# Router logits kept in PSUM until a group is routed, and the variance fed to ScalarE's logarithm with epsilon as its bias

**Trace summary.** One profiled execution on the slowest core, in us unless ns is written; L12 is line 12 of the kernel. 1 busy time (PEld: TensorE's weight loads), 2 busy tenths in 40 slices (PEclk: granted clock), 3 DMA queues, 4 the chain that ended last, 5 costly groups with the idle time before them and its releaser, 6 DMA issues.

```text
span 578.0 us, 14761 instructions
## 1 busy us (share of the span) xinstructions
PE 379.8 (66%) x4184; PEld 337.1 (58%) x4185; DVE 464.3 (80%) x1092; ACT 305.3 (53%) x658; POOL 314.8 (54%) x344
## 2 busy tenths in 40 slices
PE   3550557761877718428999999999999999700000
PEld 3350546650766617317989999998989889600000
DVE  4669888888888898666888888899999999786424
ACT  1441557981898817417667776677666666400000
POOL 3258100001777727777777200778860887788672
PEclk9955777875788958758999999999999999955555
DMA  3499002543558522513755443556553555453231
GB/s 107 146 344 341 2 1 65 154 140 92 157 164 237 168 51 87 166 50 91 143 142 145 109 100 93 143 141 136 139 127 93 131 132 138 114 161 112 64 86 54
DMA packets 129664, 73.19 MB, mean 127 GB/s; under 512 B 53728, under 2 KB 122976, under 8 KB 129376
## 3 DMA queue, kind: packets, MB, share of 16 engines
q1 hardware_dynamic: 121440, 56.02, 35.0%
q0 software_dynamic: 8192, 16.79, 11.0%
HBM read 21.75 MB, written 34.90 MB: 98 GB/s over the span
## 4 chain that ended last, share of the span: by engine, by line
PE 38%; DVE 26%; POOL 16%; issue 10%; ACT 4%; DMA 3%; DVEq 2%; SPq 0%; ACTq 0%; POOLq 0%
PE psA L1131 16%; POOL ROW L490 16%; PE psA L1119 8%; PE psV L1119 4%; PE psH L1119 4%; DVE ATT L734 3%; PE psH L1029 2%; DVE X L803 2%; DMA X<-in_x 2%; DVE stats L677 2%; DVE stats L810 2%; DVE w_bound L913 2%; ACT HH L577 1%; ACT ATT L571 1%; DVE HL L796 1%
## 5 line engine op out<-in xcount | busy, mean ns | idle before, releaser
L490 POOL DMA_INDIRECT ROW<-slot_out,POS x128 | 150.0, 1172 | 93.5 <-DMA slot_out<-VP 54.6
L479 POOL DMA_INDIRECT slot_rows<-ROW,POS x128 | 131.5, 1027 | 115.1 <-DVE EXPT L888 76.7
L1131 PE MATMUL psA<-WST,ATT 128*128 x2040 | 139.0, 221 | 2.1 <-DVE VP L957 1.6
L1131 PEld LDWEIGHTS psA<-WST,ATT 128*128 128x128 f16 x2040 | 124.9, 98 | 12.4 <-issue 3.7
L948 DVE SCALAR_TENSOR_TENSOR ATT<-ATT,f_scales 128x1024 f16<-128x1024 f32 x85 | 109.2, 1284 | 3.0
L632 ACT ACTIVATE ATT<-psA,b1T,f_scales 128x256 f32<-128x256 f32 x172 | 83.1, 564 | 35.7 <-PE psA L1119 35.7
L946 DVE TENSOR_SCALAR ATT<-ATT,f_scales 128x1024 f16<-128x1024 f32 x85 | 65.3, 768 | 21.9 <-ACT ATT L632 21.2
L1119 PE MATMUL psA<-WT,WST 128*128 128x256 f16 x516 | 65.7, 279 | 5.7 <-DVE RT L876 3.7
L632 ACT ACTIVATE ATT<-psV,b1T,f_scales 128x256 f32<-128x256 f32 x84 | 42.9, 561 | 36.9 <-PE psH L1119 35.2
L1119 PEld LDWEIGHTS psA<-WT,WST 128*128 x516 | 48.5, 99 | 13.5 <-issue 6.2
L1029 PE MATMUL psH<-ident,ATT 128*128 128x128 f32 x64 | 14.2, 360 | 57.1 <-DVE ATT L734 57.1
(11 more groups left out here) (199 smaller groups left out, 696.4 us busy)
## 6 DMA issues: line engine op xcount, KB each, us to landing
slot_out<-VP SPq DMA_DIRECT2D x85, 128.0 KB
slot_rows<-zero SPq DMA_DIRECT2D x8, 1024.0 KB, 7.2
X<-in_x SPq DMA_DIRECT2D x8, 512.0 KB, 7.4
WST<-in_W SPq DMA_DIRECT2D x2, 2048.0 KB, 11.8
WST<-WT SPq DMA_DIRECT2D x16, 256.0 KB, 2.3
out<-X SPq DMA_DIRECT2D x16, 256.0 KB, 2.4
slot_rows<-zero SPq DMA_DIRECT2D x3, 896.0 KB, 4.8
slot_rows<-ROW,POS POOLq DMA_INDIRECT x128
```

The source lines that it names most:

```text
L479: nc.gpsimd.indirect_dma_start(xg[g], bass.IndirectOffsetOnAxis(ap=POS[:, k * TILES + t:k * TILES + t + 1], axis=0), ROW[:, t * 2 * D:(t + ...
L490: nc.gpsimd.indirect_dma_start(YG[:, o:o + D], None, yg[g], bass.IndirectOffsetOnAxis(ap=POS[:, i:i + 1], axis=0)).then_inc(gathered[c % 2 ...
L1131: last = mm(psD[k % 2][:, h * D:(h + 1) * D], a[:, k % 2, i:i + TOK], W2S[:, ds(e * 2 * FF + b * FF + m * D, D)], start=(m == 0 and c == 0 ...
```

**Old kernel.**

| what | value |
|---|---|
| time, median of 3 | 580.17 us (579.09 to 580.22) |
| the profiled execution's own time | 579.69 us |
| its span | 578.0 us |
| VectorE (DVE) busy | 464.3 us, 80% |
| TensorE (PE) busy | 379.8 us, 66% |
| ScalarE (ACT) busy | 305.3 us, 53% |
| GpSimd (POOL) busy | 314.8 us, 54% |
| 100 to 183 us (attention with weight split), of 83.0: DVE, ACT, PE | 70.78, 61.37, 54.30 us |
| 262 to 505 us (experts), of 243.0: PE, DVE | 237.38, 218.99 us |
| 505 to 578 us (gather and mix), of 73.0: POOL, DVE | 48.71, 38.73 us |

**Task.**

```python
h = _layernorm(x) * (1 + ca) + sa
x = x + ga * attention(h)            # causal linear attention, blended with a memory
h = _layernorm(x) * (1 + cb) + sb    # _layernorm: (x - m) / sqrt(v + 1e-5)
...
gate = jax.nn.softmax(flat_x @ w_gate.T, axis=-1)      # 8 logits per token
topk_scores, topk_idx = jax.lax.top_k(gate, TOP_K)     # TOP_K = 2
cw = (jax.nn.one_hot(topk_idx, N_EXPERTS) * topk_scores[..., None]).sum(axis=1)
h = jax.nn.gelu(jnp.einsum('td,edh->teh', flat_x, W1) + b1, approximate=False)
y = jnp.einsum('teh,ehd->ted', h, W2) + b2
out = jnp.einsum('ted,te->td', y, cw)
x = x + gb * out
```

**Patch.** The group's logits stay in the PSUM tile psQK, columns 256 and up (at most 192 columns), and routing reads them there. The scaled copy to SBUF (LGT) and its semaphores go; the scale is applied in the exponential of routing. TensorE's logit matmuls get an output offset that depends on the pair. VectorE no longer adds epsilon to the variance: ScalarE's logarithm reads the variance with a bias tile `tiny` holding epsilon, and VectorE's Newton step adds epsilon itself, still in three instructions.

```diff
-                    nc.scalar.activation(rstd2[:, 1, :], rstd2[:, 0, :], ACT.Ln).then_inc(ln2_ln, 1)
+                    nc.scalar.activation(rstd2[:, 1, :], meanvar2[:, :, 1], ACT.Ln, bias=tiny[:]).then_inc(ln2_ln, 1)
...
-                nc.scalar.activation(RT[:, 1, :], RT[:, 0, :], ACT.Exp).then_inc(ez_ready, 1)
+                nc.scalar.activation(RT[:, 1, :], RT[:, 0, :], ACT.Exp, scale=x_scales[:, 4:5]).then_inc(ez_ready, 1)
...
-                    rs(newton(rs, rstd2[:, 2, :], rstd2[:, 0, :], rstd2[:, 3, :]))
+                    y, a = rstd2[:, 2, :], rstd2[:, 0, :]
+                    rs(nc.vector.scalar_tensor_tensor(out=a, in0=meanvar2[:, :, 1], scalar=LN_EPS, in1=y, op0=ALU.add, op1=ALU.mult))
+                    rs(nc.vector.scalar_tensor_tensor(out=a, in0=a, scalar=-0.5, in1=y, op0=ALU.mult, op1=ALU.mult))
+                    rs(nc.vector.scalar_tensor_tensor(out=y, in0=a, scalar=1.5, in1=y, op0=ALU.add, op1=ALU.mult))
...
-                    last.then_inc(stats_link, 1)
-                    ge(dve, stats_link, q + 1)
-                    nc.vector.tensor_scalar(rstd2[:, 0, :], meanvar2[:, :, 1], LN_EPS, None, ALU.add).then_inc(var_ready, 1)
-                if has(r):
-
-                    ge(dve, lg_done, r + 1)
-                    nc.vector.tensor_scalar(LGT[:, ds(r * PT * E, PT * E)], psQK[:, SEQ:SEQ + PT * E], x_scales[:, 4:5], None,
-                                            ALU.mult).then_inc(lgt_ready, 1)
+                    last.then_inc(var_ready, 1)
...
-                lg = LGT[:, first * E:(first + gt) * E].rearrange("p (t e) -> p t e", e=E)
-                dve.wait_ge(lgt_ready, PAIRS_TO[g])
+                lg = psQK[:, SEQ:SEQ + n].rearrange("p (t e) -> p t e", e=E)
+                dve.wait_ge(lg_done, PAIRS_TO[g])
...
-                    ge(pe, lgt_ready, p - 2)
...
-                    ge(pe, lgt_ready, r)
                     for t in range(PT):
-                        h, l, o = HH[:, t * TOK:(t + 1) * TOK], HL[:, t * TOK:(t + 1) * TOK], SEQ + t * E
-                        mm(psQK[:, o:o + E], h, wgh[:, 0:E], start=True, stop=False)
-                        mm(psQK[:, o:o + E], h, wgh[:, E:2 * E], start=False, stop=False)
-                        last = mm(psQK[:, o:o + E], l, wgh[:, 0:E], start=False, stop=True)
+                        h, l = HH[:, t * TOK:(t + 1) * TOK], HL[:, t * TOK:(t + 1) * TOK]
+                        o = psQK[:, ds(SEQ + ((r - PAIRS_TO[g] + GPAIRS[g]) * PT + t) * E, E)]
+                        mm(o, h, wgh[:, 0:E], start=True, stop=False)
+                        mm(o, h, wgh[:, E:2 * E], start=False, stop=False)
+                        last = mm(o, l, wgh[:, 0:E], start=False, stop=True)
```

More of the change, by code:

```diff
@@ L114, in build_adaln_block @@
         meanvar2 = sb("meanvar2", [128, PT, 2], f32)
-        rstd2 = sb("rstd2", [128, 4, PT], f32)
+        rstd2 = sb("rstd2", [128, 3, PT], f32)
         HH = sb("HH", [128, PT * TOK], f16)
@@ L119, in build_adaln_block @@
         wgh = sb("wgh", [128, 2 * E], f16)
-        LGT = sb("LGT", [128, TILES * E], f32)
+        tiny = sb("tiny", [128, 1], f32)
         RT = sb("RT", [128, 12, GTM * E], f32)
@@ L195, in build_adaln_block @@
         rc_link, rc_ready, t1_ready, t2_ready = sem("rc_link"), sem("rc_ready"), sem("t1_ready"), sem("t2_ready")
-        stats_link, var_ready, ln2_ln, ln2_exp, newton_link = (sem("stats_link"), sem("var_ready"), sem("ln2_ln"),
+        var_ready, ln2_ln, ln2_exp, newton_link = (sem("var_ready"), sem("ln2_ln"),
                                                                sem("ln2_exp"), sem("newton_link"))
         xn2_ready, xn2_turned, h2t_ready = sem("xn2_ready"), sem("xn2_turned"), sem("h2t_ready")
-        hi_ready, lo_ready, lg_done, lgt_ready = sem("hi_ready"), sem("lo_ready"), sem("lg_done"), sem("lgt_ready")
+        hi_ready, lo_ready, lg_done = sem("hi_ready"), sem("lo_ready"), sem("lg_done")
         parts_turned, row_ready = sem("parts_turned"), sem("row_ready")
@@ L234, in steps @@
             for p in range(-1, 4):
-                step(p, p % 2, p // 2)
+                step(p, p % 2, p // 2, 0)
                 after.get(p, lambda: None)()
-            for first, end, n_of, g in ((0, 2, 0, 0), (2, 4, 1, None), (4, 5, None, 1)):
+            for first, end, n_of, of, last_of in ((0, 2, 0, 0, True), (2, 4, 1, 1, False), (4, 5, None, 1, True)):
                 with eng.Fori(first, end) as n:
                     for k in range(2):
-                        step(2 * n + 4 + k, k, n + 2, **({"weights": n_of} if weights and n_of is not None else {}))
-                if g is not None:
-                    route(g)
+                        step(2 * n + 4 + k, k, n + 2, of, **({"weights": n_of} if weights and n_of is not None else {}))
+                if last_of:
+                    route(of)
             for p in range(PAIRS - 2, PAIRS + 2):
-                step(p, p % 2, p // 2)
+                step(p, p % 2, p // 2, GROUPS - 1)
             last()
@@ L431, in _ @@
             nc.gpsimd.memset(MEMO[:], 0.0).then_inc(const_ready, 1)
+            nc.gpsimd.memset(tiny[:], LN_EPS).then_inc(const_ready, 1)
             nc.gpsimd.memset(zero[:], 0.0).then_inc(zero_ready, 1)
@@ L540, in _, with step @@
             first_norm(0)
-            def step(p, j, half, weights=None):
+            def step(p, j, half, g, weights=None):
                 q, r = p - 1, p - 2
                 if has(r):
+                    if isinstance(r, int) and r == 0:
+                        act.wait_ge(const_ready, 6)
                     ge(act, var_ready, r + 1)
-                    nc.scalar.activation(rstd2[:, 1, :], rstd2[:, 0, :], ACT.Ln).then_inc(ln2_ln, 1)
+                    nc.scalar.activation(rstd2[:, 1, :], meanvar2[:, :, 1], ACT.Ln, bias=tiny[:]).then_inc(ln2_ln, 1)
                     ge(act, ln2_ln, r + 1)
@@ L719, in _ @@
             link(nc.vector.tensor_scalar(memo[:], psV[:, D:2 * D], gate_terms[:, 4:5], None, ALU.mult))
-            dve.wait_ge(const_ready, 5)
+            dve.wait_ge(const_ready, 6)
             nc.vector.tensor_copy(MEMO[:, :, 0:1], mn2[:].rearrange("p (o c) -> p o c", o=1).broadcast_to([128, PAIRS, 1]))
@@ L837, in route @@
                 tt, ts, stt = nc.vector.tensor_tensor, nc.vector.tensor_scalar, nc.vector.scalar_tensor_tensor
-                lg = LGT[:, first * E:(first + gt) * E].rearrange("p (t e) -> p t e", e=E)
-                dve.wait_ge(lgt_ready, PAIRS_TO[g])
+                lg = psQK[:, SEQ:SEQ + n].rearrange("p (t e) -> p t e", e=E)
+                dve.wait_ge(lg_done, PAIRS_TO[g])
+                dve.wait_ge(bnd_all, 2)
                 dve.wait_ge(route_const, GROUPS + 1)
@@ L1008, in _, with step @@
             last.then_inc(ga_mm, 1)
-            def step(p, j, half):
+            def step(p, j, half, g):
                 q, r = p - 1, p - 2
@@ L1137, in _ @@
                 pe.wait_ge(ws_moved[i], 16 * (E + 1))
-            pe.wait_ge(lgt_ready, PAIRS)
             pe.wait_ge(row_ready, PAIRS)
```

**Effect.** About level: a run takes 0.36% less time than it did.

The changed kernel takes 578.53 us in the median of 20 runs (575.98 to 580.92); the kernel before, run beside it, 580.66 us (579.09 to 583.4). The ratio is 0.9964, 95% interval 0.9952 to 0.9976: faster by 2.1 us, 0.36%, where 4.7 us were forecast. The time lies inside the forecast range; the gain is less than half of the forecast one.

What follows compares the result with a forecast made beforehand. The prediction took VectorE's closed path in the attention steps as the bound, with ScalarE next in weight steps. Sum: 580.2 - 3.2 - 2.2 + 0.7 = 575.5 us, range 573.0 to 579.6.

Steps and rivals of the forecast that it cites:

- The main cause of the gain: Attention steps, VectorE from HL subtraction to normalisation: epsilon addition (209 ns) and logits' copy (251 to 261 ns) leave the closed path.
- 3.2 were forecast: Eight weight-splitting attention steps: only about 0.4 us each can go before ScalarE becomes the limit, giving 3.2 us.
- 2.2 us were booked for the first steps, the last ones and those before a routing: Attention steps outside the weight steps: a further gain of 2 to 2.5 us, entered in the sum as 2.2.
- The counterweights: Added costs: TensorE's four computed addresses per loop step, perhaps 0.5 us in all; routing's two matrix bank reads, 0.1 us each.
- The feared way to slower: Computed addresses delay TensorE's queue 0.3 us in each of ten loop steps, nothing gained: 583 us; slower got 0.08.

**Why the prediction was right in kind and wrong in size.**

**The main cause of the gain was forecast and held.** In the steps that split weights, VectorE's instructions between the residual (X) and the mask product (AM) lay on the closed path, the chain of instructions that sets a step's length. Taking out the epsilon addition and the logits' copy shortened that stretch in most of them from about 4.25 to 3.80 us. The Newton step, VectorE's refinement of the reciprocal root, then came 0.24 us after the start of ScalarE's exponential in five of the seven weight steps without a routing (0.27 and 0.48 in the others), where it had been 0.61 to 0.72, and ScalarE became the limit after some 0.4 us, as the forecast said. Over the eight weight steps that is 2.72 us, where 3.2 were forecast: seven steps gave 2.62, and the eighth, with a routing between the two instructions, 0.10. The kernel got faster by 2.1 us, 580.66 to 578.53, ratio 0.9964 (0.9952 to 0.9976).

**Why it was 2.1 us and not 4.7.** In the two traces the weight steps' 2.72 us and 0.41 us from the steps around them and ahead of a routing, less 0.73 us for the longer logarithm, make 2.40 us. The lower clock in TensorE's transposes took back 1.40 and the other stretches 0.33, which leaves 0.67 us in this pair.

**First failure, and the largest: 2.2 us were booked for the first steps, the last ones and those before a routing, and 0.41 came.** The stretch ahead of the first routing got 0.43 us shorter, the first steps 0.32 us shorter and the steps after the weights 0.34 us longer. In a second pair of traces, with extra matmuls that keep TensorE busy in both kernels, the three changed by -0.35, +0.07 and +0.27 us, together nothing. In the last steps the mask product waits for TensorE (after: 0.83 us in one of them). The last routing gets its maximum 0.3 us sooner after the normalisation, but its exponential stands on ScalarE behind the copy of the rows, which waits for TensorE. And at the second routing, where the copy's removal shows (0.38 us from the last statistics instruction to the routing's maximum, 0.77 before), VectorE's last statistics instruction waited 0.44 us for nothing that the profile shows ("issue"), as this timeline of VectorE after, 196 to 203 us, has it:

```profile
200.02 0.87 DVE L816 BATCH_NORM_STATS2 stats<-X 128x6 f32<-128x128 f32 x4
201.33 0.38 DVE L819 BATCH_NORM_AGGREGATE meanvar<-stats 128x2 f32<-128x6 f32 x4 [0.44 <-issue]
201.71 0.36 DVE L842 TENSOR_REDUCE RS<-psQK 128x24 f32<-128x192 f32 x1
```

This wait stands at the same place in all four traces of the changed kernel, with and without the bias tile and the extra matmuls, and in none of before; its cause is open. The prediction gave no row for the 2.2 us and did not say what would limit these steps next. It had said so for the weight steps, and there it was right.

**Second failure: the price on ScalarE was missing from the sum.** The logarithm took 292 ns with the bias tile and 200 without it, and in the weight steps, where the forecast itself made ScalarE the limit, that is on the path: 0.73 us over eight steps in the traces. In time, leaving the bias tile out gave 577.53 us against 578.53, and with TensorE kept busy 574.87 against 575.22; neither difference is clear of the runs' spread.

**Third failure: TensorE's part of the path, and its clock, were left out.** The forecast called ScalarE busy without a gap through the weight step. In the trace of before it waits 1.18 us in that step for the four transposes on TensorE, so their time is on the path too. TensorE's granted clock falls from 2.4 to 1.2 GHz in each of the weight steps looked at, for some 3 us, and in one step of the changed kernel for nearly 7. In five of the eight weight steps of before the transposes ran at 2.4 GHz, and in those looked at the fall came in the matmuls behind them, which are off the path. In the changed kernel six of the eight had the transposes themselves at 1.2 GHz, against three of before: 1.40 us given back in this pair of traces. In one such step TensorE had been idle 1.36 us ahead of the projection, against 0.86 before, and then 1.64 us ahead of the transposes, against 1.74.

With 32 matmuls a step whose output nobody reads, put into those idle stretches, the transposes ran at 2.4 GHz in all eight weight steps of the kernel before and in seven of the changed one. The kernel before fell to 578.55 us (ratio 0.9960, 0.9947 to 0.9974), the changed one to 575.22 us (0.9903, 0.9884 to 0.9922). So the clock's cost is shown for each kernel. That the change moved it is shown by one trace of each only; the distance between the two kernels grew from 2.1 to 3.3 us when the clock was held, which points the same way but is not clear of the intervals.

**The counterweights.** 0.7 us were charged for computed addresses and for reads from PSUM, neither price from a row. The reads cost next to nothing: routing's reduction takes 354 ns from PSUM and 349 from SBUF. TensorE's queue does compute four addresses a loop step (66 ns each). The logits' matmuls behind them are not on the path, but the transposes, which are, start 0.06 to 0.08 us later in every second step, 0.27 us over the eight; whether that is the addresses' price is not shown. The feared way to slower, TensorE's queue held up by 0.3 us in each of ten steps, did not occur.

**What the two halves are worth.** Taking out the logits' copy alone gave nothing that can be measured (580.73 us against 580.97), nor with TensorE kept busy (578.70 against 578.55). The copy had run in the shadow of the epsilon addition: without it the next VectorE instruction came 0.09 us sooner, not 0.25. The variance half alone was not tried.

**What stays open.** From the first normalisation to the first expert matmul the two traces differ by 0.67 us (202.03 and 201.36), the medians by 2.1; with the extra matmuls in both kernels they differ by 1.27 us (199.23 and 197.96), the medians by 3.3. The traces catch single executions, whose place in the spread (575.98 to 580.92 us for the changed kernel) is chance. Part of that chance lies ahead of the first normalisation, which started between 55.79 and 57.41 us in eight traces. The load of the input that VectorE waits for ended 0.70 us later in the trace of the changed kernel than in that of before (31.85 and 31.15), which is most of the 0.85 us by which its first normalisation is later. With the extra matmuls it came 1.21 us sooner in the changed kernel. There the first attention's matmuls ran at 1.2 GHz throughout in the kernel before and partly at 2.4 in the changed one. How much of the gain in the medians lies outside the steps of the table is therefore not known.

**What to carry to other kernels.**

When an instruction leaves the closed path of a software pipeline, work out for every kind of step what limits it next, and add there what the change puts on that engine: an activation of four elements that got a tile as its bias was 46% longer. Two short VectorE instructions that don't wait for each other cost here less than the sum of their durations (0.34 us from the first one's start to the next instruction, for 170 and 251 ns); read the distance between the starts of their neighbours, with and without. And where TensorE idles for one to two microseconds in a step and then stands on the path, try matmuls whose output nobody reads in the gap: here they were worth about as much (2.4 us of 581) as the tuning under study (2.1).

**What the runs showed of the hardware that was not expected.**

- More TensorE work made the kernel faster. 32 matmuls of 128x128 f16 a step raised the granted clock of 88 to 182 us from 0.77 to 0.93 in the kernel before, which went from 580.97 to 578.55 us. In the changed kernel four f32 transposes that had taken 1.11 us at 1.2 GHz took 0.65.
- The changed kernel's runs with them lie within 1.5 us (574.31 to 575.77, 6 runs), without them within 4.9 us (575.98 to 580.92, 20 runs); in the kernel before the spread is 3.2 us (12 runs) with them and 4.3 us (20 runs) without. The counts differ, and the kernel with the logits' part alone spreads over 3.4 us with them (12 runs), so that the clock makes much of the spread is not shown.
- In all four traces of the changed kernel (with and without the bias tile, with and without the matmuls) the VectorE instruction behind a drain waited 0.44 us as "issue" at the same place, the last loop step ahead of the second routing. In both traces of the logits' part alone one waited 0.45 us in the step after the first routing. Neither trace of the kernel before has such a wait there.
